# The third layer's attention: a loop over four batches becomes one sequence of 32 tiles

### What is the reference?

```python
x = x + _L2_attn_ref(_layernorm(x, axis=-1))

def _L2_attn_ref(x):
    EPS = 1e-08
    norms = jnp.linalg.norm(x, axis=-1)
    dots = jnp.einsum('bil,bjl->bij', x, x)
    sim = dots / jnp.maximum(norms[:, :, None] * norms[:, None, :], EPS)
    atten = jax.nn.softmax(sim, axis=-1)
    out = jnp.einsum('bij,bjl->bil', atten, x) + x
    return out
```

### What was edited?

The hardware loop is unrolled into one sequence over 32 tiles without barriers between the batches. The norms' squares of batch 0 are made by VectorE, of batches 1 and 2 by GpSimd, of the last by ScalarE, all at the start, and one square root and one inversion serve batches 1 to 3. TensorE alternates the products of tile n with the weighted sums of tile n - 8, of the batch before; `E`, `rrow` and PSUM's `dots` have two buffers, and the row of norms has a PSUM buffer of its own. The copy of `XNT` into `xs` is gone, and the row is made by two matmuls of 512 columns where eight of 128 made it. `X + XN` is added by GpSimd ahead, so that VectorE's second addition of each tile is gone. The diff, with the removed lines (all in the listing above) cut:

```diff
@@ l2_attention_stage: the loop over the batches and its body (all of it in the listing above) go @@
-        with nc.Fori(0, BATCH) as b:
-            with nc.Block(no_gpsimd_drain=True) as block:
...
+        xv = st.sb("xv", [P, TILES, P + 1])
+        squares = st.sb("squares", [P, BATCH - 1, BLOCKS, P])
+        norm2, norm, rnorm = (st.sb(n, [P, TILES]) for n in ("norm2", "norm", "rnorm"))
+        rtotal = st.sb("rtotal", [P, 2])
+        rrow = st.sb("rrow", [P, 2, SEQ])
+        E = st.sb("E", [P, 2, BLOCKS, SEQ])
+        dots = st.ps("dots", (P, 2, SEQ))
+        rows = st.ps("rows", (P, SEQ))
+        s = st.sems("ones_set xv_ready squared base_ready own_squares norm2_first norm2_rest norm_first norm_rest rnorm_ready "
+                    "diag_ready row_ready rrow_ready scale_ready dots_ready sim_ready exps out_ready rtotal_ready added")
+        LAST = BATCH - 1
+        def of_batch(buf, b):
+            return buf[:, b * BLOCKS:(b + 1) * BLOCKS]
+        with nc.Block(no_gpsimd_drain=True) as block:
+            @block.gpsimd
+            def _(g):
+                g.memset(xv[:, :, P:P + 1], 1.0).then_inc(s["ones_set"], 1)
+                g.tensor_copy(xv[:, 0:BLOCKS, 0:P], XN[:, 0:BLOCKS, :]).then_inc(s["xv_ready"], 1)
+                for b in range(1, LAST):
+                    g.tensor_tensor(squares[:, b], of_batch(XN, b), of_batch(XN, b), ALU.mult).then_inc(s["squared"], 1)
+                for b in range(BATCH):
+                    if b >= 1:
+                        g.tensor_copy(xv[:, b * BLOCKS:(b + 1) * BLOCKS, 0:P], of_batch(XN, b)).then_inc(s["xv_ready"], 1)
+                    g.tensor_tensor(of_batch(X, b), of_batch(X, b), of_batch(XN, b), ALU.add).then_inc(s["base_ready"], 1)
+                g.wait_ge(s["base_ready"], BATCH)
+                g.wait_ge(s["xv_ready"], BATCH)
+            @block.scalar
+            def _(a):
+                def row(b):
+                    a.wait_ge(s["row_ready"], b + 1)
+                    if b >= 2:
+                        a.wait_ge(s["scale_ready"], (b - 1) * BLOCKS)
+                    a.activation(rrow[:, b % 2, :], rows[:], ACT.Copy).then_inc(s["rrow_ready"], 1)
+                for t in range(LAST * BLOCKS, TILES):
+                    last = a.activation(squares[:, 0, t % BLOCKS, :], XN[:, t, :], ACT.Square, accum_out=norm2[:, t:t + 1])
+                last.then_inc(s["own_squares"], 1)
+                a.wait_ge(s["norm2_first"], 2)
+                a.activation(of_batch(norm, 0), of_batch(norm2, 0), ACT.Sqrt).then_inc(s["norm_first"], 1)
+                a.wait_ge(s["norm2_rest"], LAST - 1)
+                a.wait_ge(s["own_squares"], 1)
+                a.activation(norm[:, BLOCKS:], norm2[:, BLOCKS:], ACT.Sqrt).then_inc(s["norm_rest"], 1)
+                row(0)
+                for b in range(BATCH):
+                        n = b * BLOCKS + t
+                        a.wait_ge(s["sim_ready"], n + 1)
+                        if b >= 2:
+                            a.wait_ge(s["out_ready"], (b - 1) * BLOCKS)
+                        a.activation(E[:, b % 2, t, :], sim[:, n % 2, :], ACT.Exp).then_inc(s["exps"], 1)
+                        if t == ROW_SLOT and b < LAST:
+                            row(b + 1)
+            @block.vector
+            def _(v):
+                def invert(r, done, at):
+                    v.wait_ge(s[done], 1)
+                    v.tensor_scalar(norm[:, r], norm[:, r], 1e-30, None, ALU.max).then_inc(s["rnorm_ready"], 1)
+                    v.wait_ge(s["rnorm_ready"], at + 1)
+                    v.reciprocal(rnorm[:, r], norm[:, r]).then_inc(s["rnorm_ready"], 1)
+                    v.wait_ge(s["rnorm_ready"], at + 2)
+                def diagonals(b):
+                    if b >= 1:
+                        v.wait_ge(s["row_ready"], b)
+                        n = b * BLOCKS + t
+                        last = v.tensor_scalar(diag[:, t, :], c.ident, rnorm[:, n:n + 1], None, ALU.mult)
+                def finish(n):
+                    v.wait_ge(s["out_ready"], n + 1)
+                    v.reciprocal(rtotal[:, n % 2:n % 2 + 1], out[:, n % 2, P:P + 1]).then_inc(s["rtotal_ready"], 1)
+                    v.wait_ge(s["rtotal_ready"], n + 1)
+                    v.wait_ge(s["base_ready"], n // BLOCKS + 1)
+                    v.scalar_tensor_tensor(out=X[:, n, :], in0=out[:, n % 2, 0:P], scalar=rtotal[:, n % 2:n % 2 + 1],
+                                           in1=X[:, n, :], op0=ALU.mult, op1=ALU.add).then_inc(s["added"], 1)
+                v.tensor_tensor(diag[:], XN[:, 0:BLOCKS, :], XN[:, 0:BLOCKS, :], ALU.mult).then_inc(s["norm2_first"], 1)
+                v.wait_ge(s["norm2_first"], 1)
+                v.tensor_reduce(of_batch(norm2, 0), diag[:], AX.X, ALU.add).then_inc(s["norm2_first"], 1)
+                invert(slice(0, BLOCKS), "norm_first", 0)
+                diagonals(0)
+                for b in range(1, LAST):
+                    v.wait_ge(s["squared"], b)
+                    v.tensor_reduce(of_batch(norm2, b), squares[:, b], AX.X, ALU.add).then_inc(s["norm2_rest"], 1)
+                for b in range(BATCH):
+                        n = b * BLOCKS + t
+                        if n > BLOCKS:
+                            finish(n - BLOCKS - 1)
+                        v.wait_ge(s["rrow_ready"], b + 1)
+                        v.tensor_scalar(scale[:, n % 2, :], rrow[:, b % 2, :], rnorm[:, n:n + 1], 1.0 / COS_EPS,
+                                        ALU.mult, ALU.min).then_inc(s["scale_ready"], 1)
+                        v.wait_ge(s["scale_ready"], n + 1)
+                        v.wait_ge(s["dots_ready"], n + 1)
+                        if n >= 2:
+                            v.wait_ge(s["exps"], n - 1)
+                        v.tensor_tensor(sim[:, n % 2, :], dots[:, n % 2, :], scale[:, n % 2, :],
+                        if n == 0:
+                            invert(slice(BLOCKS, TILES), "norm_rest", 2)
+                        if t == DIAG_SLOT and b < LAST:
+                            diagonals(b + 1)
+                for n in range(TILES - BLOCKS - 1, TILES):
+                    finish(n)
+                v.wait_ge(s["added"], TILES)
+            @block.tensor
+            def _(pe):
+                def row(b):
+                    pe.wait_ge(s["diag_ready"], b + 1)
+                    if b >= 1:
+                        pe.wait_ge(s["rrow_ready"], b)
+                    for k in range(2):
+                        last = pe.matmul(rows[:, k * 512:(k + 1) * 512], c.ones,
+                                         diag[:, 4 * k:4 * k + 4, :].rearrange("p t n -> p (t n)"), start=True, stop=True)
+                    last.then_inc(s["row_ready"], 1)
+                def similar(n):
+                    b, t = n // BLOCKS, n % BLOCKS
+                    mine = XNT[:, b * SEQ:(b + 1) * SEQ]
+                    if n >= 2:
+                        pe.wait_ge(s["sim_ready"], n - 1)
+                    for k in range(2):
+                        last = pe.matmul(dots[:, n % 2, k * 512:(k + 1) * 512], mine[:, t * P:(t + 1) * P],
+                                         mine[:, k * 512:(k + 1) * 512], start=True, stop=True)
+                    last.then_inc(s["dots_ready"], 1)
+                def weigh(n):
+                    b, t = n // BLOCKS, n % BLOCKS
+                    if t == 0:
+                        pe.wait_ge(s["exps"], (b + 1) * BLOCKS)
+                        pe.wait_ge(s["xv_ready"], b + 1)
+                    if n >= 2:
+                        pe.wait_ge(s["added"], n - 1)
+                    for k in range(BLOCKS):
+                        last = pe.matmul(out[:, n % 2, 0:P + 1], E[:, b % 2, k, t * P:(t + 1) * P], xv[:, b * BLOCKS + k, :],
+                                         start=(k == 0), stop=(k == BLOCKS - 1))
+                    last.then_inc(s["out_ready"], 1)
+                pe.wait_ge(s["ones_set"], 1)
+                row(0)
+                for b in range(BATCH):
+                        similar(b * BLOCKS + t)
+                        if b >= 1:
+                            weigh((b - 1) * BLOCKS + t)
+                        if t == ROW_SLOT and b < LAST:
+                            row(b + 1)
+                for t in range(BLOCKS):
+                    weigh(LAST * BLOCKS + t)
+        st.end_step()
+DIAG_SLOT = 3
+ROW_SLOT = 5
```

More of the change, by code:

```diff
@@ L2175, in l2_attention_stage @@
         diag = st.sb("diag", [P, BLOCKS, P])
-        rrow = st.sb("rrow", [P, SEQ])
+        rrow = st.sb("rrow", [P, 2, SEQ])
         scale = st.sb("scale", [P, 2, SEQ])
         sim = st.sb("sim", [P, 2, SEQ])
-        E = st.sb("E", [P, BLOCKS, SEQ])
-        mean = st.sb("mean", [P, 2, P])
-        wide = st.ps("wide", (P, 2, SEQ))
+        E = st.sb("E", [P, 2, BLOCKS, SEQ])
+        dots = st.ps("dots", (P, 2, SEQ))
+        rows = st.ps("rows", (P, SEQ))
         out = st.ps("out", (P, 2, 512))
```

(14 more changed lines are left out.)

### Where does the old version spend its time?

How to read it: one execution, slowest core, us unless ns; L and a number is a source line. 1 busy time by engine, 2 the same in 40 slices (tenths; PEclk the granted TensorE clock), 3 DMA queues, 4 the chain that set the end, 5 groups by cost and what they waited for, 6 DMA issues and landing times. The chain is left out here.

```text
span 8256.2 us, 273787 instructions
## 1 busy us (share of the span) xinstructions
PE 6903.7 (84%) x119720; PEld 4913.8 (60%) x119720; DVE 5790.4 (70%) x10595; ACT 3976.8 (48%) x6628; POOL 2842.2 (34%) x2110
## 2 busy tenths in 40 slices
PE   7999699999996998998998998998997779445566
PEld 3444478888885665665665665665665556345434
DVE  6666389999996885885885885885886557752366
ACT  3555145555553774775775775775775212210121
POOL 0101033323332773773773773773772000001000
PEclk8999599999998999999999999999998889555556
DMA  0000000000001221221221221221220000000000
GB/s 15 1 1 1 3 6 4 4 4 4 4 3 33 69 69 45 69 69 41 71 72 41 69 72 42 69 69 45 69 72 24 2 15 1 3 3 4 5 0 13
DMA packets 187955, 249.19 MB, mean 30 GB/s; under 512 B 58997, under 2 KB 85492, under 8 KB 185844
## 3 DMA queue, kind: packets, MB, share of 16 engines
q1 hardware_dynamic: 186740, 231.40, 10.6%
HBM read 27.84 MB, written 2.10 MB: 4 GB/s over the span
## 5 line engine op out<-in xcount | busy, mean ns | idle before, releaser
L1701 POOL TENSOR_TENSOR XNT<-XNT 128x1024 f32<-128x1024 f32 x384 | 908.8, 2367 | 309.0 <-DVE XNT L1875 309.0
L1775 PE MATMUL wa_front<-w_wqkv,wa_xsT 128*128 128x512 f32 x1920 | 951.6, 619 | 49.9 <-ACT wa_kT L1756 29.6
L1704 POOL TENSOR_TENSOR XNT<-XNT,wa_rnorm 128x1024 f32<-128x1024 f32 x320 | 608.8, 1902 | 349.1 <-DVE wa_rnorm L1883 349.1
L1872 DVE TENSOR_TENSOR XNT<-wa_front,w_scaled 128x1024 f32<-128x1024 f32 x320 | 381.7, 1193 | 292.8 <-ACT wa_sq L1721 292.8
L1775 PEld LDWEIGHTS wa_front<-w_wqkv,wa_xsT 128*128 128x128 f32 x1920 | 333.4, 193 | 314.0 <-issue 281.8
L446 PE MATMUL a0h_ring<-a0h_QT,a0h_KT 32*128 32x512 f32 (+3 forms) x1536 | 448.7, 556 | 14.3 <-ACT a0h_E L564 10.4
L564 ACT ACTIVATE a0h_E<-a0h_ring 128x512 f32<-128x512 f32 (+1 forms) x640 | 320.6, 555 | 287.6 <-PE a0h_ring L446 285.8
L1721 ACT ACTIVATE wa_sq<-wa_front 128x1024 f32<-128x1024 f32 x320 | 324.9, 1015 | 185.5 <-PE wa_front L1775 184.9
L1875 DVE TENSOR_TENSOR XNT<-wa_front,w_scaled 128x512 f32<-128x512 f32 x640 | 408.6, 680 | 0.0
L1887 DVE TENSOR_REDUCE wa_norm<-wa_sq 128x16 f32<-128x1024 f32 x320 | 386.8, 1209 | 0.0
L1781 PEld LDWEIGHTS wa_front<-consts,XNT 128*128 128x128 f32 x2560 | 292.7, 143 | 141.8 <-POOL XNT L1704 66.8
(11 more groups left out here) (632 smaller groups left out, 18051.1 us busy)
## 6 DMA issues: line engine op xcount, KB each, us to landing
wa_v_look<-wa_v_all SPq DMA_DIRECT2D x960, 128.0 KB, 2.4
wa_v_look<-wa_v_all SPq DMA_DIRECT2D x640, 64.0 KB, 2.0
wal_v_look<-wal_v_all SPq DMA_DIRECT2D x192, 128.0 KB, 2.3
wal_v_look<-wal_v_all SPq DMA_DIRECT2D x128, 64.0 KB, 2.0
w_wqkv<-in_L_ffn_Wqkv_dram SPq DMA_DIRECT2D x6, 1024.0 KB, 6.0
w_wo<-in_L_ffn_Wo_dram SPq DMA_DIRECT2D x6, 512.0 KB, 6.7
w_wqkv<-in_L_ffn_Wqkv_dram SPq DMA_DIRECT2D x12, 256.0 KB, 7.1
f2w_raw<-in_L_ffn_w_dram SPq DMA_DIRECT2D x48, 64.0 KB, 1.9
```

Of the source, the lines that this page charges most:

```text
L1701: g.tensor_tensor(rot[:, at], rot[:, at], part[:, at], ALU.add).then_inc(s[summed], 1)
L1704: g.tensor_tensor(rot[:, at], rot[:, at], spread(rnorm[:, at, :], HDW), ALU.mult).then_inc(s[done], 1)
L1775: last = pe.matmul(front[:, first + i, :], xsT[:, slot, :], wqkv[:, (2 * n + i) * 512:(2 * n + i + 1) * 512], start=True, stop=True)
L1872: v.tensor_tensor(rot[:, n], src, cos, ALU.mult)
```

### How fast was the old version?

| what | value |
|---|---|
| device time, median of three | 8264.78 us |
| profiled execution, span | 8256.2 us |
| TensorE matmul busy | 6903.7 us (84%) |
| VectorE busy | 5790.4 us (70%) |
| ScalarE busy | 3976.8 us (48%) |
| GpSimd busy | 2842.2 us (34%) |
| this stage, four turns of the loop | 6395.4 to 6578.7 us of the span |

### What was expected?

TensorE, alternating products and weighted sums, was taken to bound the one changed stage; its terms summed to 138 us in place of 183, 45 us off the end. Predicted: 8221 us, range 8198 to 8244 us.

### Did it help?

Change in run time: -0.47%.

The changed kernel took 8233.84 us, the median of nine runs (8209.62 to 8243.19), against 8271.62 us for the kernel before in nine runs (8244.22 to 8279.47). The ratio is 0.9953, with a 95% interval of 0.9941 to 0.9965: 38 us faster. The profiled executions of the two kernels differ by 47.2 us (8256.2 and 8209.0), of which the stage itself, taken from its first instruction to the next stage's first, explains 39.7: 184.3 us before and 144.6 us after. The other 7.5 us lie where the programs are the same, and differ from execution to execution.

A forecast was written before the change was run, and what follows sets the result against it.

The forecast's parts named there:

- its sum: Whole stage: 13 us prologue, 18 products, 84 interleaved, 5 rows, 2 waits, 14.3 last weighted sums, 1.5 tail: 138 for 183.
- The likeliest case: Whole kernel: the change makes it faster by over 0.5%, chance 0.6.
- the band given 0.37: Whole kernel: the time stays within 0.5% of the kernel before, chance 0.37.
- TensorE bounds the alternation at 3.51 us a tile: Interleaved part: products 1.72 us plus weighted sums 1.79 us a tile; VectorE's 1.97 and 0.7 us fit under it.
- The prologue of 13 us: Stage's start, once: 13 us, with the second square root and two more reductions before the copy of the first row.
- case of a slower kernel: Dense stretch at half speed, GpSimd's additions slowing VectorE: TensorE work up to 196 us, kernel 8315; slower by over 0.5%: 0.03.
- The clock: TensorE over the stage: 0.87 of full speed before, low after idle preludes; without these it should stay nearer to full.
- The price of a clock that stayed at 0.87: TensorE part of the stage: some 12 us longer if the clock stayed at 0.87.
- the 98 us of TensorE work: TensorE's work in the dense stretch, which half speed would stretch to up to 196 us.
- No more is to be had than TensorE's busy time of 138.6 us: Whole stage: TensorE's own busy time of 138.6 us, though pipelined records lengthen it, says no more than 45 us is gained.

### Why was the prediction nearly right, and where it missed?

The main cause of the gain: the stage, the third layer's attention, shrank from 184.3 to 144.6 us in the trace. 20.7 us of it come from the alternation, in which TensorE does the products of one tile and the weighted sums of a tile of the batch before in turn (with it alone undone the stage took 165.3 us). The other 19.0 us come from all the rest of the change together, the single sequence with the norms made ahead above all: three prologues and barriers are gone. Its smaller parts (the copy of `XNT` gone, fewer matmuls for the row of norms, VectorE's second addition moved to GpSimd) weren't taken out singly. The gain would be some 8 us larger had GpSimd's early additions not held up VectorE: without them the stage took 136.7 us.

- **The size and the range.** 8221 us was predicted, 8198 to 8244 as the range, against 8233.84 us measured, 13 us above. Of these, 7 us are the kernel before, 8264.78 us in three runs and 8271.62 in nine; 6 us are the gain, 38 us where the forecast took 44 off (its sum gives 45). The likeliest case, faster by over 0.5%, was given 0.6; the measured 0.47% (0.35 to 0.59) lies just inside the band given 0.37, and its interval reaches into the other, so which of the two it is stays open. That the time came out inside the range is in part luck: a prologue 10 us too long was set off by 3.5 us less behind it, and the range of 23 us to either side was wide enough for the rest.
- **TensorE bounds the alternation at 3.51 us a tile.** The sum takes 1.72 us for a tile's products and 1.79 us for its weighted sums. Right: the profile after has products every 3.51 us (four records 0.43 us apart, then 1.79 us of weighted sums), without a gap. VectorE's work fitted under it, as said. Batch 0's products and everything to the last weighted sum took 105.5 us (18.7 + 86.8), where the terms of the sum add up to 109 (18 + 84 + 5 + 2). The 3.5 us less are the first of the three rows and the products of batch 1's first tile, 1.72 us each: they found room in batch 0's 18.7 us, which VectorE bounds. The end took 16.1 us against 15.8.
- **The prologue of 13 us.** The time to the first scaling (VectorE's first work on a tile of products) was to be 13 us. This is the step that failed: it took 23.0 us. The sum priced the second square root and two reductions, but put the work of GpSimd beside VectorE there at nothing. The prediction named "GpSimd's additions slow VectorE" only as part of its case of a slower kernel, where it had no time of its own. In the trace the eight 128x128 diagonal matrices that VectorE makes from the first batch's inverse norms took 13.77 us instead of 1.66. With the additions taken from GpSimd the first scaling came at 14.7 us instead of 23.0; with the eight diagonals made as one instruction, and GpSimd's work untouched, at 11.9 us, and the diagonals took 2.63 us; and with eight additions a turn given to GpSimd in the kernel before, the diagonals went from 1.66 to 12.9 us in every turn and the stage from 184.3 to 233.0 us. Each waiting VectorE instruction lost the rest of the GpSimd instruction under way, and in a series a whole one each: 2.38 and 1.06 us beside GpSimd instructions of 2.34 and 1.03 us. The Trainium skill, page "SBUF — State Buffer", section "Who interferes with whom", names a mechanism: VectorE and GpSimd share a port pair as an exclusive lock, and of two instructions that both take it the one that comes second is blocked for the whole of the first; `tensor_scalar` can take the pair, `tensor_reduce` on this chip never does. The traces agree: the diagonals, made by `tensor_scalar`, waited, and the reductions beside GpSimd's instructions took 1.2 us throughout. They show the wait, and not the port behind it.
- **The clock.** It was to stay nearer to full speed than the 0.87 of before. Right: the granted clock was 0.93 over the whole stage, and 1.00 from the first scaling to its end. In the kernel before it was 0.67 over the ten microseconds (6440 to 6450 us) that hold a barrier and part of a prologue, with TensorE busy for 2.4 us of them. The changed kernel's one prologue has 0.55, and none follows it. Idle preludes were not the only place: with the alternation undone it was 0.82 to 0.89 in each batch's weighted sums, behind an idle 2.95 us, and that was worth some 8 us. The kernel before had this in three of its four turns (0.91, 0.89 and 0.82); the 14.4 us of weighted sums that the sum works with were read from the one turn at 1.00. The price of a clock that stayed at 0.87 was put at 12 us, which fits the 84 us of alternation alone; for the 98 us of TensorE work that the prediction names elsewhere it would be 15.
- **No more is to be had than TensorE's busy time of 138.6 us.** This step was wrong as an argument, though it came out near: 136.5 us was reached with the eight diagonals made as one instruction, and 122.6 us is TensorE's busy time in the changed stage. The old figure held time at the lower clock, and a pipelined product's record lasts 621 ns on average where the next comes 430 ns later.

What stays open: each part of the gain is read from one trace of each kernel; whole runs scatter by 15 to 40 us, as much as the parts or more. Running GpSimd's additions later, under the alternation, wasn't tried.

### What carries over to other kernels?

Work moved to GpSimd isn't free while VectorE runs many short instructions on SBUF of the kinds that wait (here `tensor_scalar`; reductions didn't): price each of these at one GpSimd instruction (here 280 ns became 1.06 to 2.38 us), and merge them into one, which took the stage from 144.6 to 136.5 us. To start GpSimd's part only when VectorE has few and long instructions is the other way, not tried here. Where a stage's turns each begin with a serial prologue, one sequence with the preparation made ahead can be worth as much as overlapping the engines, here at most 19 of 40 us, and overlap pays twice where it fills gaps behind which TensorE's clock is lower, here some 8 of its 20.7 us.

### What did the runs show of the hardware that was not expected?

- A VectorE instruction waits however small it is: beside GpSimd a clamp of 8 elements in a partition took 1.25 us instead of 0.17, and one of 24 elements 2.07 us. But not every kind waits: the reciprocal of 8 elements right behind the first clamp took its 0.20 us, and reductions of 1024 elements 1.2 us.
- Eight short instructions beside a steady GpSimd stream let one GpSimd instruction through each, so the two engines take turns: 13.77 us for 1.66 us of work, while the same result as one instruction of 1024 elements took 2.63 us.
- The loss goes both ways: GpSimd's copy of 128x1024 took 2.10 us instead of 1.04 where VectorE's product of two SBUF operands had begun just before (6381.62 against 6381.65 us, their starts).
- An idle TensorE gap of 2.94 to 2.95 us in front of a batch's weighted sums was followed by a stretch at a mean granted clock of 0.82 to 0.91 in 11 cases of 12 (four each in the kernel before, with the alternation undone, and with eight additions a turn on GpSimd). In the twelfth, the third turn of the kernel before, and behind a gap of 2.75 us between products, with the diagonals made as one instruction, it stayed at 1.00; so it did behind the gaps of 0.7 to 1.0 us in the changed kernel. The gap alone doesn't decide it, and what else does isn't shown.
